# Graph kernel on eight cores: degree from two operations, the norm of the score weights by a matmul with ones, weights loaded at strip 3

## The edit

The degree operations are rewritten: VectorE computes `deg` scaled by `rs_sq`, and GpSimd raises it to the power -0.5, which gives `dinv_s` at once. The squares of `wa` are summed over the partitions by a TensorE product with a matrix of ones into a corner of PSUM, which ScalarE copies out, and no longer by `partition_all_reduce`. `WA_AT` goes from 7 to 4, so the weights are loaded behind strip 3 and multiplied at strips 4 to 7. The `best` jobs, `take_norm` and `bounds` are at other strips. The general path makes its own degree power. Constants move from `exps` to `minus_one` and `halves`.

```diff
-WA_AT = 7
+WA_AT = 4
...
-                if k == 5:
+                if k == WA_AT - 1:
                     sp.dma_start(w_early[:], w_v).then_inc(w_in, 16)
...
             for k in range(NB):
-
                 one = slice(k, k + 1)
-                pool.wait_ge(summed, k + 1)
-                nc.gpsimd.tensor_scalar(deg[:, one], row_sums[:, one], 0.5, 1.0, ALU.mult, ALU.add).then_inc(deg_ready, 1)
-                pool.wait_ge(deg_ready, 2 * k + 1)
-                nc.gpsimd.tensor_scalar(deg[:, one], deg[:, one], TINY, None, ALU.max).then_inc(deg_ready, 1)
-                pool.wait_ge(deg_ready, 2 * k + 2)
-                nc.gpsimd.tensor_tensor(deg_pow[:, one], deg[:, one], exps[:, 0:1], ALU.pow).then_inc(pow_ready, 1)
-                if k == 0:
-                    pool.wait_ge(roots_ready, 1)
-                pool.wait_ge(pow_ready, k + 1)
-                nc.gpsimd.tensor_tensor(dinv_s[:, one], deg_pow[:, one], root[:, one], ALU.mult).then_inc(scale_ready, 1)
+                pool.wait_ge(deg_ready, k + 1)
+                nc.gpsimd.tensor_tensor(dinv_s[:, one], deg[:, one], halves[:, 0:1], ALU.pow).then_inc(scale_ready, 1)
...
-                if k == 12:
-
-                    pool.wait_ge(norm_ready, 1)
-                    nc.gpsimd.partition_all_reduce(norm_sq[:, H:2 * H], norm_sq[:, 0:H], P, SUM).then_inc(norm_sum, 1)
-                if k == 13:
-                    pool.wait_ge(norm_got, 1)
-                    nc.gpsimd.tensor_tensor(far[:, 1:2], far[:, 0:1], exps[:, 1:2], ALU.pow).then_inc(norm_pow, 1)
+            pool.wait_ge(norm_got, 1)
+            nc.gpsimd.tensor_tensor(far[:, 1:2], far[:, 0:1], halves[:, 1:2], ALU.pow).then_inc(norm_pow, 1)
...
                 if k == HB - 1:
                     hold(1)
+                    act.wait_ge(norm_turned, 1)
+                    nc.scalar.copy(norm_sq[:, H:2 * H], norm_bank).then_inc(norm_sum, 1)
                     act.wait_ge(held_ready, 2 * HB)
...
-            beside = {4: lambda: best(0), 5: lambda: best_at(0), 6: lambda: best(1), 8: lambda: best_at(1), 11: square_norms,
-                      13: take_norm, 14: bounds}
+            beside = {WA_AT + CT: square_norms, 9: lambda: best(0), 10: lambda: best_at(0), 11: lambda: best(1), 13: lambda: best_at(1),
+                      NB - 2: take_norm, NB - 1: bounds}
...
                 dve.wait_ge(summed, k + 1)
+                nc.vector.tensor_scalar(deg[:, one], row_sums[:, one], half_sq[:, one], rs_sq[:, one], ALU.mult, ALU.add).then_inc(deg_ready, 1)
                 scale(now)
+                dve.wait_ge(deg_ready, k + 1)
                 scale(1 - now)
...
                 for j in range(HB):
                     if first:
                         make_room(i, j)
+                    if first and i == 2 and j == HB - 1:
+                        pe.wait_ge(norm_ready, 1)
+                        nc.tensor.matmul(norm_bank, ones_f[:], norm_sq[:, 0:H], start=True, stop=True).then_inc(norm_turned, 1)
+                        pe.wait_ge(norm_sum, 1)
```

More of the change, by code:

```diff
@@ L12 @@
 AX = mybir.AxisListType
-SUM = bass.bass_isa.ReduceOp.add
 CORES = 8
@@ L160, in graph_kernel @@
         wa_part = [at(f"wa_{n}", 201 * K + 512 * i, [P, CT, 2 * H], F32R) for i, n in enumerate(("hi", "lo"))]
+        ones_f = at("ones_f", 201 * K, [P, P])
         used = {"first": 203 * K, "second": 202 * K}
@@ L179, in graph_kernel @@
         rs_sq = little("rs_sq", [P, NB])
-        root = little("root", [P, NB])
+        half_sq = little("half_sq", [P, NB])
         diag_hi = little("diag_hi", [P, NB], F32R)
@@ L190, in graph_kernel @@
         norm_sq = little("norm_sq", [P, 2 * H])
-        exps = little("exps", [P, 4])
+        minus_one = little("minus_one", [P, 1])
+        halves = little("halves", [P, 2])
         spare_row = little("spare_row", [P, EB])
@@ L230, in graph_kernel @@
         pick_pairs, pick_rows, ps_nodes = ps_pick[:, 256:256 + 2 * MORE], ps_pick[:, 0:OB * P], ps_pick[:, 0:(OB + 1) * P]
+        norm_bank = acc[:, HB - 1, 0:H]
         got, got_s2 = [acc[:, b, :] for b in (4, 5, 7)], acc[:, 0, 0:(OB + 1) * H].rearrange("p (g h) -> p g h", h=H)
@@ L259, in graph_kernel @@
         diag_here, root_step, rs_pow, rs_made = sem("diag_here"), sem("root_step"), sem("rs_pow"), sem("rs_made")
-        rs_turned, rs_kept, roots_ready = sem("rs_turned"), sem("rs_kept"), sem("roots_ready")
+        rs_turned, rs_kept = sem("rs_turned"), sem("rs_kept")
         summed, scaled = sem("summed"), sem("scaled")
-        deg_ready, pow_ready, dinv_ready, scale_ready = sem("deg_ready"), sem("pow_ready"), sem("dinv_ready"), sem("scale_ready")
+        deg_ready, dinv_ready, scale_ready = sem("deg_ready"), sem("dinv_ready"), sem("scale_ready")
         now_ready, kept_ready, squared, checked = sem("now_ready"), sem("kept_ready"), sem("squared"), sem("checked")
@@ L270, in graph_kernel @@
         chi_ready, clo_ready = sem("chi_ready"), sem("clo_ready")
-        pick_step, norm_ready, norm_sum, norm_got = sem("pick_step"), sem("norm_ready"), sem("norm_sum"), sem("norm_got")
+        pick_step, norm_ready, norm_turned, norm_sum, norm_got = sem("pick_step"), sem("norm_ready"), sem("norm_turned"), sem("norm_sum"), sem("norm_got")
         pairs_at, pairs_listed, pairs_kept, pair_got = sem("pairs_at"), sem("pairs_listed"), sem("pairs_kept"), sem("pair_got")
@@ L275, in graph_kernel @@
         pair_scored, pair_weighed = sem("pair_scored"), sem("pair_weighed")
-        norm_pow, mask_ready, counted, needed_ready = sem("norm_pow"), sem("mask_ready"), sem("counted"), sem("needed_ready")
+        mask_ready, counted, needed_ready = sem("mask_ready"), sem("counted"), sem("needed_ready")
+        norm_pow = sem("norm_pow")
         spots_summed, onehot_ready, listed, list_ready = sem("spots_summed"), sem("onehot_ready"), sem("listed"), sem("list_ready")
@@ L322, in __init__ @@
                 self.again_step = sem("way_again_step")
+                self.deg_again = sem("way_deg_again")
+                self.deg_powed = sem("way_deg_powed")
                 self.again_in = sem("way_again_in")
@@ L482, in _ @@
             nc.gpsimd.memset(ones_bf[:], 1.0).then_inc(consts, 1)
[L483 to L486, removed]
+            nc.gpsimd.memset(ones_f[:], 1.0).then_inc(consts, 1)
+            nc.gpsimd.memset(minus_one[:], -1.0).then_inc(consts, 1)
+            nc.gpsimd.memset(halves[:, 0:1], -0.5).then_inc(consts, 1)
+            nc.gpsimd.memset(halves[:, 1:2], 0.5).then_inc(consts, 1)
+            pool.wait_ge(consts, 6)
             nc.gpsimd.affine_select(out=ident[:], in_=ident[:], compare_op=ALU.not_equal, fill=1.0, base=0,
@@ L500, in _ @@
             pool.wait_ge(root_step, 1)
-            nc.gpsimd.tensor_tensor(rs_first[:], diag_low[:], exps[:, 0:1].to_broadcast([P, NB]), ALU.pow).then_inc(rs_pow, 1)
+            nc.gpsimd.tensor_tensor(rs_first[:], diag_low[:], halves[:, 0:1].to_broadcast([P, NB]), ALU.pow).then_inc(rs_pow, 1)
             for k in range(NB):
                 one = slice(k, k + 1)
-                pool.wait_ge(summed, k + 1)
-                nc.gpsimd.tensor_scalar(deg[:, one], row_sums[:, one], 0.5, 1.0, ALU.mult, ALU.add).then_inc(deg_ready, 1)
-                pool.wait_ge(deg_ready, 2 * k + 1)
-                nc.gpsimd.tensor_scalar(deg[:, one], deg[:, one], TINY, None, ALU.max).then_inc(deg_ready, 1)
-                pool.wait_ge(deg_ready, 2 * k + 2)
-                nc.gpsimd.tensor_tensor(deg_pow[:, one], deg[:, one], exps[:, 0:1], ALU.pow).then_inc(pow_ready, 1)
-                if k == 0:
-                    pool.wait_ge(roots_ready, 1)
-                pool.wait_ge(pow_ready, k + 1)
-                nc.gpsimd.tensor_tensor(dinv_s[:, one], deg_pow[:, one], root[:, one], ALU.mult).then_inc(scale_ready, 1)
+                pool.wait_ge(deg_ready, k + 1)
+                nc.gpsimd.tensor_tensor(dinv_s[:, one], deg[:, one], halves[:, 0:1], ALU.pow).then_inc(scale_ready, 1)
                 for n in range(2 * (k - WA_AT), 2 * (k - WA_AT) + 2) if WA_AT <= k < WA_AT + CT else ():
@@ L545, in inv_std @@
                 pool.wait_ge(path.var_ready, i + 1)
-                nc.gpsimd.tensor_tensor(rstd[i % 2][:], var_eps[i % 2][:], exps[:, 0:1], ALU.pow).then_inc(path.rstd_ready, 1)
+                nc.gpsimd.tensor_tensor(rstd[i % 2][:], var_eps[i % 2][:], halves[:, 0:1], ALU.pow).then_inc(path.rstd_ready, 1)
             def tail(path):
@@ L550, in tail @@
                     pool.wait_ge(path.tail_var, b + 1)
-                    nc.gpsimd.tensor_tensor(rstd[b][:], var_eps[b][:], exps[:, 0:1], ALU.pow).then_inc(path.rstd_step, 1)
+                    nc.gpsimd.tensor_tensor(rstd[b][:], var_eps[b][:], halves[:, 0:1], ALU.pow).then_inc(path.rstd_step, 1)
             def fetch(dst, src, idx, done):
@@ L572, in _ @@
             with pool.Else():
+                pool.wait_ge(full.deg_again, 1)
```

(20 more changed lines are left out.)

## The computation

```
def adjacent_mat(adj):
    adj = adj + jnp.eye(adj.shape[0])
    deg = jnp.sum(adj, axis=1)
    dinv = jnp.where(deg > 0, deg ** (-0.5), 0.0)
    return dinv[:, None] * adj * dinv[None, :]

S = adjacent_mat((adj + adj.T) * 0.5)
x = layernorm(x + (1e-08 * ones @ S) @ x)        # as written in the source
...
seq    = (x @ W_seq).reshape(N, H, DH)
score1 = einsum('nhd,d->hn', seq, a1);  score2 = einsum('nhd,d->hn', seq, a2)
scores = leaky_relu(score1[:, :, None] + score2[:, None, :]) + (1 - adj) * -65500
hidden = einsum('hij,jhd->ihd', softmax(scores), seq) @ W_out + b_out
out    = layernorm(x + elu(hidden))
```

## Where the time went without the edit

| | |
|---|---|
| time, median of 3 (lowest to highest) | 306.16 us (305.37 to 310.12) |
| the profiled execution, its own time | 307.99 us |
| its span, slowest core (all cores) | 306.2 us (293.9 to 306.2) |
| PE busy | 239.4 us (78%) |
| DVE busy | 190.8 us (62%) |
| ACT busy | 134.9 us (44%) |
| POOL busy | 91.0 us (30%) |
| shares of the chain that ended last | PE 37%, DVE 18%, DMA 16%, issue 12%, POOL 8%, ACT 6% |

### Profiler output for the unedited kernel

One profiled execution on the slowest core, in us unless ns is written; L12 is line 12 of the kernel. 1 busy time (PEld: TensorE's weight loads), 2 busy tenths in 40 slices (PEclk: granted clock), 3 DMA queues, 4 the chain that ended last, 5 costly groups with the idle time before them and its releaser, 6 DMA issues.

```text
span 306.2 us, 3062 instructions; the slowest of 8 cores (293.9 to 306.2 us)
## 1 busy us (share of the span) xinstructions
PE 239.4 (78%) x1091; PEld 192.6 (63%) x1091; DVE 190.8 (62%) x295; ACT 134.9 (44%) x180; POOL 91.0 (30%) x114
## 2 busy tenths in 40 slices
PE   1648579958399997994657887995999999994960
PEld 1636457846278875783536675884888887873940
DVE  2487888469778887950786869582155754316251
ACT  0489889806669577340669331140122410300110
POOL 6144443033556551010543994034000000000000
PEclk9958899987969999999695998999899998998695
DMA  7999996899884777853023900409100000000002
GB/s 165 321 331 321 338 337 180 269 319 339 314 297 139 262 272 266 304 177 132 0 68 91 324 3 0 137 1 305 72 0 2 0 0 2 0 0 1 0 5 73
DMA packets 14245, 47.22 MB, mean 154 GB/s; under 512 B 1424, under 2 KB 5520, under 8 KB 9872
## 3 DMA queue, kind: packets, MB, share of 16 engines
q1 hardware_dynamic: 13776, 44.35, 44.2%
q0 software_dynamic: 448, 2.62, 2.3%
HBM read 46.44 MB, written 0.52 MB: 153 GB/s over the span
## 4 chain that ended last, share of the span: by engine, by line
PE 37%; DVE 18%; DMA 16%; issue 12%; POOL 8%; ACT 6%; SPq 1%; POOLq 0%; DVEq 0%; ACTq 0%
DMA t_stage<-adj_t 13%; PE acc L1263 10%; PE acc L1317 10%; PE acc L1343 6%; DVE t_stage L876 5%; DMA e_rows<-adj,e_get 3%; PE acc L1401 3%; POOL deg L508 2%; POOL deg L510 2%; PE acc L1308 2%; DVE v_lo L777 2%; ACT v_hi L598 2%; POOL deg_pow L512 2%; PE acc L1369 1%; DVE held L913 1%
## 5 line engine op out<-in xcount | busy, mean ns | idle before, releaser
L1263 PE MATMUL acc<-v_hi,now_hi 128*128 128x512 f32 x128 | 59.8, 468 | 35.8 <-DVE v_lo L777 35.8
L1263 PEld LDWEIGHTS acc<-v_hi,now_hi 128*128 128x128 f32 x128 | 29.5, 231 | 47.0 <-issue 40.3
L1263 PE MATMUL acc<-v_lo,now_hi 128*128 128x512 f32 x128 | 58.1, 454 | 0.0
L872 DVE SCALAR_TENSOR_TENSOR t_stage<-t_stage,rs,rs_row 128x1024 f32<-128x1024 f32 x32 | 39.6, 1280 | 0.4
L1263 PE MATMUL acc<-v_hi,kept 128*128 128x512 f32 x96 | 37.9, 395 | 0.3 <-ACT held L613 0.3
L1263 PE MATMUL acc<-v_lo,kept 128*128 128x512 f32 x96 | 37.5, 390 | 0.0
L876 DVE SCALAR_TENSOR_TENSOR t_stage<-a_stage,t_stage 128x2048 f32<-128x2048 f32 x14 | 32.0, 2286 | 7.1 <-DMA t_stage<-adj_t 7.0
L508 POOL TENSOR_SCALAR deg<-row_sums 128x1 f32<-128x1 f32 x16 | 9.9, 618 | 84.7 <-DVE t_stage L876 73.2
L1263 PEld LDWEIGHTS acc<-v_lo,now_hi 128*128 128x128 f32 x128 | 29.2, 228 | 6.5
L585 ACT CAST now_hi<-t_stage 128x1024 fp32r<-128x1024 f32 x16 | 16.8, 1049 | 26.1 <-DVE t_stage L872 20.9
L1317 PE MATMUL acc<-z_hi,c_hi 128*128 128x512 f32 x64 | 26.2, 409 | 0.0
(11 more groups left out here) (224 smaller groups left out, 462.8 us busy)
## 6 DMA issues: line engine op xcount, KB each, us to landing
t_stage<-adj_t SPq DMA_DIRECT2D x16, 1024.0 KB, 9.9
a_stage<-adj SPq DMA_DIRECT2D x14, 1024.0 KB, 7.7
x_tile<-x SPq DMA_DIRECT2D x16, 256.0 KB, 10.5
own_rows<-adj SPq DMA_DIRECT2D x2, 1024.0 KB, 10.3
own_cols<-adj_t SPq DMA_DIRECT2D x2, 1024.0 KB, 6.1
w_early<-w_seq SPq DMA_DIRECT2D x1, 1024.0 KB, 13.7
w_raw<-w_seq SPq DMA_DIRECT2D x1, 1024.0 KB, 6.1
wo_raw<-w_out SPq DMA_DIRECT2D x1, 1024.0 KB, 5.4
```

Of the source, the lines that this page charges most:

```text
L872: nc.vector.scalar_tensor_tensor(out=t, in0=t, scalar=rs[:, one], in1=rs_row[:, half_cols(half)], op0=ALU.mult, op1=ALU.mult).then_inc(sca ...
L1263: mm = nc.tensor.matmul(acc[:, j, :], rows[:, j * P:(j + 1) * P], v[:, k, :], start=(first and n == 0), stop=(last and n == 1))
```

## A guess before measuring

The prediction took the relay of engines per strip, broken by the norm's all-reduce, to hold up the end. It summed 306 - 11 (stall and degree chain) - 3 (early weights) + 1 (products with ones) to about 293 us, range 287 to 298.

## Measured

The edit saved 1.5% of the run time.

| | before | changed |
|---|---|---|
| time, median (lowest to highest), 10 runs each | 306.99 us (303.92 to 311.48) | 301.31 us (300.18 to 303.13) |
| ratio, 95% interval | | 0.985 (0.981 to 0.989) |
| span of the slowest core in the profile | 306.2 us | 298.7 us |
| GpSimd busy | 91.0 us | 73.0 us |
| VectorE busy | 190.8 us | 194.1 us |

A forecast was written before the change was run, and what follows sets the result against it.

The forecast's parts named there:

- The all-reduce as a break of 10 us on the path of the end: At strip 13: summing the norm on TensorE readies the strip near 137.7 instead of 147.9 us, about 10 us.
- The shorter degree chain, about 1 us each at strips 14 and 15: GpSimd's degree scale: dropping the 1.29 us first step saves about 1 us per strip; a VectorE operation returns 0.1 to 0.2.
- The weights at strip 3 as a net gain of 3 us: Transfer queue: the 1 MB load leaves the queue ahead of strip 6, delays strip 4 instead; 3 us net gain.
- That strip 4's delay would be made up before the end: Strips after 4: the early load delays strip 4, yet 3 us net gain was counted, with no later loss listed.
- The product with ones at 1 us: On TensorE: the products with ones and ScalarE's wait for them cost about 1 us, behind a queue of strips.
- The strongest rival, early load and products that hold the strips back, about 302 us: Strips 4 to 7: early load and weight products starve TensorE as much as the stall did; within 2%, chance 0.06.

## Review

### Why the prediction missed

**The all-reduce as a break of 10 us on the path of the end: right, and the main cause of the gain.** In the kernel before, GpSimd spent 10.14 us idle ahead of `partition_all_reduce`, 1.15 in it and 11.49 behind it, while strip 13 was waiting, and VectorE and then TensorE ran dry. With the all-reduce alone put back into the changed kernel the time rose from 0.985 to 1.014 of the kernel before, about 9 us. Strip 13 to the last `v_lo` took 31.2 us before and takes 22.3 after, as means of the cores. The prediction put the end of the last `v_lo` 11 us earlier for this and the shorter degree chain together; with these two changed and the load, the products and the searches at their old strips it came 10.0 us earlier and the time fell to 0.967, about 10 us. The Trainium skill, "GPSIMD Engine Reference", section "2.1 Instruction dispatch", puts about 6 us with no visible instruction on the first call to a freshly loaded routine; the shortest of the 16 gaps ahead of the all-reduce in these two kernels agree (5.60 and 5.67 us), while the longest is 11.51. The gaps behind it are 7.5 to 11.8 us.

**The shorter degree chain, about 1 us each at strips 14 and 15: the mechanism right, the size a little small.** Where VectorE scales the strip beside them, the chain before took from 28.99 to 32.41 us (strip 2), and now VectorE's `deg` and one power take from 28.79 to 30.65, 1.6 us less:

```profile
28.99 1.28 POOL L508 TENSOR_SCALAR deg<-row_sums 128x1 f32<-128x1 f32 x1 [4.13 <-DVE t_stage L876]
...
32.22 0.19 POOL L516 TENSOR_TENSOR dinv_s<-deg_pow,root 128x1 f32<-128x1 f32 x1
```

```profile
28.79 0.27 DVE L880 TENSOR_SCALAR deg<-row_sums,half_sq,rs_sq 128x1 f32<-128x1 f32 x1
28.98 2.47 DVE L865 SCALAR_TENSOR_TENSOR t_stage<-t_stage,rs,rs_row 128x1024 f32<-128x1024 f32 x2
29.14 1.51 POOL L511 TENSOR_TENSOR dinv_s<-deg,halves 128x1 f32<-128x1 f32 x1 [6.04 <-DVE deg L880]
```

The power takes 1.51 us beside VectorE's scaling of the strip; at strip 13 with the all-reduce put back, where VectorE was idle, it took 0.59 on all eight cores. The Trainium skill, "SBUF — State Buffer", section "SBUF: two separate sides", calls the port pair of the two engines "an exclusive lock, not a bandwidth split", also for a VectorE operation with two SBUF inputs against a GpSimd operation that reads SBUF; the scaling has two, and the trace agrees. The chain was not changed alone, so its own share of the time is not shown.

**The weights at strip 3 as a net gain of 3 us: this step failed, in its sign, and it is most of the miss.** The prediction said that the load would come out from under strip 6's transfer and delay strip 4 instead. Both happened. With the degree and the norm changed and the load, the products and the searches at their old strips the kernel took 294.38 us (0.967); with the load alone moved from strip 5 to strip 3 it took 297.67 (0.977), about 3 us more by the ratios, and strip 8 and the last `v_lo` came 3.8 us later. What was mis-sized is strip 4's delay. It was 8.2 us, while strip 6 won back 4.5 of them. The 1 MB at the 330 GB/s of the stretch accounts for only 3 (an estimate from these two numbers). For a while the transfers did not even run at their rate: from 37 to 41 us the DMA share on the profiled core was 0.31 with 79 GB/s in the changed kernel, with strip 4's transfer pending, and 1.03 with 360 GB/s without the early load. A load under which little waited was put ahead of one that the next strip needed at once.

**That strip 4's delay would be made up before the end: wrong.** The prediction counted nothing for it at the later strips. What strip 6 does not win back stays: with the load alone early, strip 4 starts 8.2 us later, strip 6 3.7, and strips 8, 10 and 13 and the last `v_lo` 3.7 to 3.8. VectorE had little room to catch up: in the changed kernel, from 100 to 123 us, it is busy 22.89 of 23 us, and strip 13 starts 4.7 us later than before.

**The product with ones at 1 us: about right, as far as one profile shows.** ScalarE idles 2.68 us for it and VectorE 6.52 us for ScalarE, which looks larger, but with the product moved on, strip 10 came 3.1 us sooner against strip 8 and only about 1 us of it reached the last strip; the ratio stayed at 0.985.

**The strongest rival, early load and products that hold the strips back, about 302 us:** it was closer than the forecast, 301.31 measured, and named the right place. The near hit is luck: it spoke of a loss as large as the stall, which would be no gain at all, and in the runs the stall's gain came and something over half of it was returned. By the end of the last `v_lo`, as means of the cores, the sum reads: 10.0 us less for the stall and the chain, 3.8 more for the load, and 2.3 more for the weight products at strips 4 to 7 and the norm's wait. That is 3.9 less, where the two profiles of the changed kernel have 4.2 and 3.9, and the time fell by about 5.

What stays open is why the transfers slowed below their rate behind the load. They did so on some cores only. With the load alone early, from 37 to 41 us, and the start of strip 4: core 0 has 81 GB/s and starts it at 51.21 us, core 2 keeps 390 GB/s and starts it at 43.79. So the cores that kept the rate were delayed by about what the bytes account for (43.79 is 3.7 us behind the mean of 40.1 without the early load), and the rest of the 8.2 goes with the slowing:

```profile
37.00:41.00 4.00, 3.10 (x14) 2.29 (x13) 1.73 (x3) 3.88 (x5) 0.00 (x0) 1.00 0.32 81
37.00:41.00 4.00, 2.13 (x10) 1.49 (x9) 1.84 (x3) 3.91 (x4) 0.03 (x1) 1.00 1.00 390
```

In the changed kernel, on the profiled core, the next strip's transfer took 21 us from issue to landing, and the issue of the one after it took 3.91 us on SyncE's queue in place of 0.33:

```profile
23.34 0.74 SPq L408 DMA_DIRECT2D w_early<-w_seq  x1
24.12 1.53 SPq L410 DMA_DIRECT2D a_rows<-a  x2
28.79 0.33 SPq L400 DMA_DIRECT2D a_stage<-adj  x1
29.39 0.87 SPq L403 DMA_DIRECT2D t_stage<-adj_t  x1
...
36.72 3.91 SPq L403 DMA_DIRECT2D t_stage<-adj_t  x1
```

On cores 4 and 6, where the transfers kept 335 and 346 GB/s, that issue took 0.33 us. The large load and the two broadcast rows of the score vectors were always moved together, and not tried apart.

### What to carry to other kernels

Before a load is moved forward in a queue that runs at full rate, ask which consumer stands behind it at its new place and how long that one can wait; the bytes over the rate were less than half of the mean delay here. A gain and a loss in one change hide each other: the same idea with its side moves left out gave 3.3% in place of 1.5%. When an engine's small steady job sits on a relay, a routine like `partition_all_reduce` on that engine costs the idle time ahead of it and behind it, some 20 us of that engine here, of which about 9 reached the end, and not its own 1 us.

### What the runs showed beside this

- `partition_all_reduce` of 128x16 itself is shown with 0.44 to 2.52 us, and keeps GpSimd from its next ordinary operation for 7.5 to 11.8 us behind it, after 5.6 to 11.5 us ahead of it, over the eight cores of two kernels.
- In 4 us with the load ahead of strip 4, the DMA share fell to 0.31 to 0.34 at 76 to 79 GB/s on the profiled cores of two kernels while a strip's transfer was pending; the same stretch without it ran at 360 GB/s. Other cores of the same kernels kept their rate, up to 390 GB/s.
- The start of strip 4 then varied between cores, from 45.3 to 50.5 us in the changed kernel, and only from 40.8 to 42.0 in the kernel before.
